# Indexed transfers of a mixture-of-experts layer that wait for TensorE's progress

**Profile.** How to read it: one execution, slowest core, us unless ns; L and a number is a source line. 1 busy time by engine, 2 the same in 40 slices (tenths; PEclk the granted TensorE clock), 3 DMA queues, 4 the chain that set the end, 5 groups by cost and what they waited for, 6 DMA issues and landing times. The chain is left out here.

```text
span 1626.3 us, 24033 instructions
## 1 busy us (share of the span) xinstructions
PE 1399.2 (86%) x7430; PEld 1199.2 (74%) x7430; DVE 909.3 (56%) x2136; ACT 714.1 (44%) x1168; POOL 932.9 (57%) x980
## 2 busy tenths in 40 slices
PE   5869999999925689989898999898597899999994
PEld 5758888888814577777676777776576788888883
DVE  5756323545446576777776666654476442255544
ACT  4323444444304455555555554543333344444430
POOL 2677227747455476676757575732147731774746
PEclk9989999999967799999999999999589899999997
DMA  9936557877343000010000000000712665777843
GB/s 370 393 133 222 197 192 262 272 239 265 119 151 104 1 1 29 11 40 14 27 14 28 14 27 1 27 16 11 290 54 104 217 217 180 257 261 254 259 150 123
DMA packets 90245, 225.46 MB, mean 139 GB/s; under 512 B 16640, under 2 KB 28928, under 8 KB 89216
## 3 DMA queue, kind: packets, MB, share of 16 engines
q1 hardware_dynamic: 65536, 156.64, 27.2%
q0 software_dynamic: 24576, 67.14, 12.5%
HBM read 114.67 MB, written 109.05 MB: 138 GB/s over the span
## 5 line engine op out<-in xcount | busy, mean ns | idle before, releaser
L362 POOL DMA_INDIRECT xg<-f_xn,f_rows x256 | 251.1, 981 | 226.1 <-PE f_xT_ps L762 106.2
L386 POOL DMA_INDIRECT f_gbuf<-yg,f_rows x256 | 264.1, 1032 | 143.8 <-issue 71.0
L794 PE MATMUL f_gu_ps<-f_wgu,f_xT 128*128 x1408 | 333.9, 380 | 0.0
L794 PEld LDWEIGHTS f_gu_ps<-f_wgu,f_xT 128*128 128x128 f32 x1408 | 254.5, 191 | 27.4
L825 PE MATMUL f_y_ps<-f_wd,f_hT 128*128 (+1 forms) x960 | 242.0, 380 | 7.3 <-DVE f_hT L621 7.3
L825 PEld LDWEIGHTS f_y_ps<-f_wd,f_hT 128*128 128x128 f32 x960 | 181.6, 190 | 35.0 <-issue 10.7
L613 DVE TENSOR_TENSOR f_h<-f_gu_ps,f_sg 128x256 f32<-128x256 f32 x176 | 74.4, 423 | 227.3 <-ACT f_sg L426 226.3
L413 ACT COPY f_xT<-f_xT_ps 128x512 f32<-128x512 f32 x232 | 136.0, 586 | 117.8 <-PE f_xT_ps L762 106.2
L639 DVE SCALAR_TENSOR_TENSOR f_xin<-f_gbuf,f_w,f_xin 128x256 f32<-128x256 f32 x256 | 124.1, 485 | 69.5 <-DMA f_gbuf<-yg,f_rows 62.6
L426 ACT ACTIVATE f_sg<-f_gu_ps 128x256 f32<-128x256 f32 x176 | 67.6, 384 | 201.8 <-PE f_gu_ps L794 201.8
L1476 DVE SCALAR_TENSOR_TENSOR at_xs<-at_raw,at_taps,at_xs 128x512 f32<-128x512 f32 x132 | 132.6, 1007 | 27.6 <-POOL at_xs L1195 23.8
(11 more groups left out here) (233 smaller groups left out, 2704.4 us busy)
## 6 DMA issues: line engine op xcount, KB each, us to landing
f_xq<-xg SPq DMA_DIRECT2D x88, 512.0 KB, 4.8
yg<-f_yo SPq DMA_DIRECT2D x176, 256.0 KB, 2.6
xg<-f_gbuf SPq DMA_DIRECT2D x32, 512.0 KB, 15.3
f_wgu<-in_gate_up SPq DMA_DIRECT2D x4, 1280.0 KB, 21.6
f_xin<-in_x SPq DMA_DIRECT2D x8, 512.0 KB, 6.9
xg<-f_xn,f_rows POOLq DMA_INDIRECT x256
f_gbuf<-yg,f_rows POOLq DMA_INDIRECT x256, 3.9
x<-f_xin SPq DMA_DIRECT2D x8, 512.0 KB, 4.1
```

Of the source, the lines that this page charges most:

```text
L362: G.indirect_dma_start(xg[g], bass.IndirectOffsetOnAxis(ap=rows[g][:, b, k:k + 1], axis=0), xn[:, SUB * TILE0[g] + b, :], None, bounds_che ...
L386: G.indirect_dma_start(gbuf[:, n % GBUF, k, :], None, yg[g], bass.IndirectOffsetOnAxis(ap=rows[g][:, b, k:k + 1], axis=0), bounds_check=2 ...
L794: last = T.matmul(gu_ps[:, j % 2, s * 2 * P:(s + 1) * 2 * P], x_of(k, s, d), weight(wgu[:, :, d, :], experts[s]), start=(d == 0), stop=(d ...
```

**Timings so far.**

- time, median of three runs: 1628.75 us
- the profiled execution's own time, and its span: 1628.06 us, 1626.3 us
- TensorE (PE) busy: 1399.2 us, 86%
- VectorE (DVE) busy: 909.3 us, 56%
- ScalarE (ACT) busy: 714.1 us, 44%
- GpSimd (POOL) busy: 932.9 us, 57%
- scatters, 256 transfers: 251.1 us busy, 981 ns each
- gathers, 256 transfers: 264.1 us busy, 1032 ns each
- chain that ended last: scatters' issue, gathers' issue: 4% and 2% of the span
- scatters waiting for a transpose of TensorE: 106.2 us, 2 times
- combines waiting for a gather: 62.6 us, 37 times
- loads of a quad, issue to landing: 88, median 4.8 us each

**Reference program.**

```python
x = x + 0.5 * ffn(layernorm(x))
x = x + attn(layernorm(x))          # state-space layer, untouched by the change
x = x + 0.5 * ffn(layernorm(x))

def ffn(x):
    tidx, tw = route(x, router_weight, e_bias)   # 4 of 16 experts for each token
    g = jnp.einsum('th,eih->tei', x, gate_w)
    u = jnp.einsum('th,eih->tei', x, up_w)
    yo = jnp.einsum('tei,ehi->teh', silu(g) * u, down_w)
    combine = jnp.zeros((T, E)).at[jnp.arange(T)[:, None], tidx].add(tw)
    return jnp.einsum('te,teh->th', combine, yo) + mlp(x, shared weights)
```

**Modification.** Ahead of each group of four indexed transfers, GpSimd waits until TensorE has finished the transpose of a given event. `PACE` names the event for each block's scatter, `PACE_BACK` that for each block's gather. The transfers, their order and the waits that were there stay.

```diff
     at_event = {e: k for k, e in enumerate(EVENTS)}
+    PACE = [[None, None, ("both", 8), ("route", 10), ("route", 11)] + [("shared", r) for r in range(3)]
+            + [("route", 13), ("route", 15), ("shared", 4), ("shared", 5)],
+            [("routed", (0, max(0, 11 * b // 7 - 5))) for b in range(GB[1])],
+            [("routed", (1, 11 * b // 7)) for b in range(GB[2])]]
+    PACE_BACK = [[("routed", (1, 9 + 11 * b // 7)) for b in range(GB[0])],
+                 [("routed", (2, max(0, 11 * b // 7 - 1))) for b in range(GB[1])],
+                 [("routed", (2, RP[2] - 1))] + [("shared", r) for r in (12, 13, 14, 15) + LATE] + [("shared", LATE[1])]]
...
             for b in range(GB[g]):
+                if PACE[g][b]:
+                    pool.wait_ge(xT_in_psum, at_event[PACE[g][b]] + 1)
                 scatter(g, b)
...
                 if n >= GBUF:
                     pool.wait_ge(combined, n - GBUF + 1)
+                pool.wait_ge(xT_in_psum, at_event[PACE_BACK[g][b]] + 1)
                 for k in range(4):
                     G.indirect_dma_start(gbuf[:, n % GBUF, k, :], None, yg[g],
```

**Predicted.** The prediction took GpSimd to bound the kernel where the change acts. From 1628.75 us it added 6.5 for group 2's shift and took off 1.0 for quicker first loads, about 1634.2 us, range 1629.0 to 1638.0.

**Outcome.** The kernel now needs 0.62% more time.

The changed kernel takes 1638.75 us (median of 9 runs, 1635.79 to 1645.85) against 1629.06 us for the kernel before (median of 10 runs, 1627.18 to 1633.55). The ratio is 1.0062, 95% interval 1.0045 to 1.0078, that is 10.1 us (7.3 to 12.7) of 1629. The kernel became slower, as forecast, by more than the forecast 5.5 us, and the median lies 0.75 us above the range. The profiled execution took 1637.51 us, its span is 1635.8 us.

The account below looks back on a forecast made before the run.

Parts of the forecast that it names:

- GpSimd bounds the stretch from group 2's scatters to the combines of group 0: Second layer: GpSimd issues 32 scatters and 48 gathers from 1374.21 us without a pause longer than 0.30 us.
- group 2 moves by one event a layer: Group 2's first block waits for pair 0 of group 1, one 3.25 us event later; two layers give 6.5 us.
- all of the shift come through as waiting: From group 2 to TensorE's matmul at 1470.43 us: contiguous GpSimd work reaches TensorE with no slack.
- after the first wait the others hardly bind: Group 2's later blocks: waits come every 5.1 us a block, also what GpSimd needs for four issues at 1.28 us.
- elsewhere the waits are met in advance: Outside group 2: waits already met show the usual 0.30 us gap; group 0's last block, 1254.60 us, follows TensorE's transpose, 1245.2.
- 0.5 us a layer back: First loads, 4.8 us each, lose a competitor as group 1's first scatters move later: 0.5 us back per layer, a guess.
- the gathers' waits are free: Waits ahead of the gathers: they already lie behind GpSimd, so no time was added for them.

**Why the forecast had the direction right and the size wrong.**

The main cause of the measured slowdown is that waits put ahead of GpSimd's scatters held an engine that had no slack, in two places in each of the two feed-forward layers. The larger is group 2: the wait list lets its scatters go one event of TensorE (the work on one pair of tiles, 3.25 us) later than GpSimd could issue them, and the 32 scatters and 48 gathers that follow back to back carry this to the combines, where VectorE and then TensorE wait. A single such wait per layer, ahead of group 2's first block in the kernel before, cost 5.7 us (3.6 to 7.8). The smaller is group 0: a wait for routing event 13 idled GpSimd about 2 us a layer, and the changed kernel without group 2's waits was 3.1 us (1.5 to 4.7) over the kernel before. The forecast had taken those waits for already met, at no cost. The two parts add up to 8.8 us, within the 10.1 us (7.3 to 12.7) of the whole. With both lists out, and the rest of the change left in, the ratio to the kernel before was 1.0 (0.999 to 1.0011).

1. Right: GpSimd bounds the stretch from group 2's scatters to the combines of group 0, and group 2 moves by one event a layer. The forecast had 6.5 us for both layers; the kernel before with a single added wait, ahead of group 2's first block, measured 5.7 us. In its trace GpSimd's first scatter of group 2 moved by 3.28 us in the second layer. That TensorE then lost a whole event there is in part luck. The forecast had all of the shift come through as waiting; in the stretch of the combines TensorE's idle time grew by only 1.95 us, and 1.33 us more came from a lower granted clock behind the longest wait (2.76 us), a term that the forecast did not have.

2. Right as the change stands, but not the whole story: "after the first wait the others hardly bind". They do not bind, because the first has already taken the event. But with the first wait alone taken out of the changed kernel it still needed 1638.53 us: in the second layer later waits of the same list held GpSimd by 3.12 us in three places. The forecast had matched the rates, 5.1 us a block on both sides, and not the offset of the list.

3. Wrong, and the step that failed: "elsewhere the waits are met in advance". By it the forecast put the waits of group 0 at nothing. It checked only the last block of group 0, which had over 9 us to spare (last transpose at 1245.2 us, block at 1254.60), and took this for all twelve. Block 8 waits for routing event 13. In the kernel before, GpSimd issued that block's first transfer ahead of the transpose which the change makes it wait for. GpSimd's row and TensorE's, kernel before:

```profile
1239.15 0.97 POOL L362 DMA_INDIRECT xg<-f_xn,f_rows  x1 [0.30 <-issue]
```

```profile
1239.74 0.60 PE L762 MATMUL f_xT_ps<-ident,f_xn 128*128 128x128 f32 x4
1240.17 0.96 PE L778 MATMUL f_hT_ps<-f_wr,f_xT 128*128 128x16 f32 x8
1240.99 0.64 PE L762 MATMUL f_xT_ps<-ident,f_xn 128*128 128x128 f32 x4
1241.46 0.96 PE L778 MATMUL f_hT_ps<-f_wr,f_xT 128*128 128x16 f32 x8
1242.27 0.64 PE L762 MATMUL f_xT_ps<-ident,f_xn 128*128 128x128 f32 x4
...
1265.44 1.11 PE L762 MATMUL f_xT_ps<-ident,f_xq 128*128 128x128 f32 x4 [14.66 <-DMA f_xq<-xg]
```

The event's transpose begins at 1239.74 us, 0.59 us after that transfer. It comes late because the one before it began at 1234.09 us, 5.65 us earlier, with a shared expert's matmuls between them, while the next ones follow every 1.3 us; after block 8 TensorE runs ahead again, and the last block looks comfortable. In the changed kernel the gap ahead of block 8 is 2.27 us instead of 0.30, so 1.97 us are lost, and all blocks behind it inherit them, since GpSimd issues without a pause. TensorE stands idle until group 0 is loaded (14.66 us in the last row), so this lies on the path. Part of it comes back through the quicker first load: in the changed kernel without group 2's waits TensorE's last pair of group 0 came 1.25 us later in the first layer and 0.50 us later in the second, counted from the layer's first scatter. Its time was 3.1 us (1.5 to 4.7) over the kernel before; the forecast had 0 us for the waits and 1.0 us back for the loads.

4. Right in mechanism, its worth not shown: the forecast gave 0.5 us a layer back, a guess, because the first load would lose the company of group 1's scatters. The load did land sooner, in 3.21 us instead of 4.52. With the waits of groups 0 and 2 taken out and the standstill of group 1 kept, TensorE's last pair of group 0 came 0.4 us sooner in each layer, near the guess, but the kernel as a whole was no faster (ratio 1.0, 0.999 to 1.0011, which leaves room for a gain of 1.0 us).

5. Right: the gathers' waits are free. Alone they gave a ratio of 1.0003 (0.9994 to 1.0013).

The forecast was 6.5 us for group 2 less 1.0 us for everything else, 5.5 us. Without group 2's waits everything else measured 3.1 us lost; with that in place of the 1.0 us gained the sum would have been 9.6 us, beside 10.1 us (7.3 to 12.7) measured. What stays open is how group 2's part depends on the rest. By medians taking its list out of the changed kernel gave back 7.5 us; with group 0's waits taken out the kernel was still 5.2 us (3.3 to 7.3) over the kernel before, and with group 2's first wait alone 5.7 us (3.6 to 7.8). The intervals overlap, and no run tells whether the two parts cost more together.

**What to carry to other kernels.**

A list of waits that shall follow another engine's progress is only free if every single entry is met before the waiting engine gets there; compare entry by entry in the trace of before, and look first at the entries right behind a long piece of the awaited engine's work. Matching rates is not enough: an offset of one event at the head of a back-to-back stretch is carried to its end, here 3.28 us in the second layer. And holding an engine back to spare others contention is worth only what the path to the end shows; here a load that was 1.3 us shorter bought no time that could be measured.

**What the runs showed of the hardware.**

A wait on GpSimd whose event has already come costs nothing that shows: the gap between two indexed transfers is 0.30 us with it and without it. A row of GpSimd from the kernel with the waits ahead of the gathers alone, where the last event awaited was a transpose:

```profile
1424.70 1.02 POOL L395 DMA_INDIRECT f_gbuf<-yg,f_rows  x1 [0.30 <-PE f_xT_ps L771]
```

That kernel's ratio to the one before was 1.0003 (0.9994 to 1.0013), with 32 such waits added a layer.

TensorE's clock added to what the waits cost. In the second layer, from the transpose of pair 20 of group 1 to that of pair 31, TensorE had waited at most 0.48 us at a time in the kernel before, and its granted clock was 1.00. With one wait added ahead of group 2 it stood idle for 2.76 us up to 1453.13 us, the granted clock from 1454 to 1456 us was 0.55, and the same 201 matmul records took 37.66 us instead of 36.33. In all four kernels with waits in group 2 the matmuls of this stretch took 37.66 to 37.67 us at a mean granted clock of 0.96; in the four without them they took 36.0 to 36.3 us at 1.00.

The first pair of group 0 comes behind a long idle time, and how fast it runs goes with the granted clock too. Windows from the first pair's transpose to the second's, with parts of the stretch, in the kernel before, in the kernel without the waits of groups 0 and 2, and in the changed kernel; the columns are given in the first line:

```profile
core 0: us, PE busy (x) PEld busy (x) DVE busy (x) ACT busy (x) POOL busy (x), PEclk, DMA share, GB/s
1265.44:1273.31 7.87, 7.87 (x29) 6.69 (x30) 0.85 (x2) 1.35 (x3) 6.04 (x7) 0.71 0.74 292
1265.44:1268.00 2.56, 2.56 (x8) 2.26 (x9) 0.00 (x0) 0.59 (x1) 1.95 (x3) 0.50 1.01 402
...
1271.00:1273.30 2.30, 2.30 (x12) 1.97 (x11) 0.42 (x1) 0.38 (x1) 1.77 (x2) 1.00 0.33 118
```

```profile
1267.84:1276.40 8.56, 8.56 (x29) 7.19 (x30) 0.85 (x2) 1.35 (x3) 5.08 (x6) 0.66 0.60 214
...
1274.00:1276.40 2.40, 2.40 (x13) 2.05 (x12) 0.42 (x1) 0.38 (x1) 1.79 (x3) 1.00 0.25 89
```

```profile
1271.67:1279.15 7.48, 7.48 (x29) 6.40 (x30) 0.85 (x2) 1.35 (x3) 4.30 (x5) 0.75 0.69 232
```

The same 29 matmul records take 8.56 us at a mean granted clock of 0.66, 7.87 us at 0.71 and 7.48 us at 0.75. Ahead of them TensorE had been idle for 13.34, 14.66 and 15.46 us. In the kernel before, the stretch starts at 0.50, the lower of the clock's two levels (1.2 GHz), and ends at 1.00, the higher (2.4 GHz); the three differ in how much of the stretch runs at the lower one. The load ahead of the pair took 3.26, 4.52 and 3.21 us, so a quick load went with the slowest and with the fastest of the three, and what sets the moment of the rise was not tested. The Trainium skill, page "TensorE: Matmul & The Clock Gate", Part 1 on the clock gate, says that the throttled clock is the default and that activity releases it; the trace agrees in that the stretch starts at 0.50 behind idle time and ends at 1.00 with TensorE busy throughout.
